# The convolution stage of a one-core kernel: own loads for small weights, a new filling of the half stages, the last norm in four pieces, variances without the aggregate instruction

## The edit

The weights of the composed step 1 and of the convolution are loaded from ScalarE's queue, with semaphores of their own; the first x comes in two halves, the second x and the edges before the other weights. The small weights' operations stand between those of the first statistics. NORM_FILL and STEP3_FILL spread the chunks over the half stages, and a chunk's product comes one half behind its transposition. The scaling of x for the residual (keep) is taken out of norm. Mean and variance are computed for a whole batch of tiles by six instructions on VectorE, in the place of one aggregate instruction per tile. The second norm of the last group is done in four pieces of two chunks. The sort steps are distributed anew.

```diff
-STEP3_FILL = ((0, 0, 0, 0, 0, 0, 0, 0), (2, 4, 2, 0, 0, 0, 0, 0), (2, 4, 2, 0, 0, 0, 0, 0), (2, 2, 2, 2, 0, 0, 0, 0))
-NORM_FILL = ((0, 2, 0, 2, 0, 2, 2, 0), (0, 0, 0, 3, 3, 3, 3, 4), (0, 0, 0, 3, 3, 3, 3, 4), (0, 0, 0, 0, 0, 2, 3, 3))
+STEP3_FILL = ((0,) * 8,) + ((2, 2, 2, 2, 0, 0, 0, 0),) * 3
+NORM_FILL = ((2, 1, 1, 1, 1, 1, 1, 0), (2,) * 8, (2,) * 8, (0, 0, 0, 0, 2, 2, 2, 2))
+KEEP_FILL = (2, 2, 2, 2, 0, 0, 0, 0)
 NORM_ORDER = tuple((kind, g, c) for kind, g in ((1, 0), (1, 1), (1, 2), (2, 0), (1, 3), (2, 1), (2, 2), (2, 3))
                    for c in range(CHUNKS))
-STEPS_AFTER = ((0, 2, 1, 1, 1, 2, 1, 0), (0, 4, 1, 1, 1, 4, 1, 0), (0, 4, 0, 4, 0, 4, 0, 0), (0, 1, 1, 1, 1, 1, 1, 0))
+STEPS_AFTER = ((0, 3, 0, 3, 0, 3, 0, 0), (0, 5, 0, 5, 0, 5, 0, 0), (0, 5, 0, 5, 0, 5, 0, 0), (0, 0, 1, 0, 1, 1, 1, 0))
...
+STATS1 = [(0, 0, 4), (0, 4, 8)] + [(g, 0, 8) for g in range(1, GROUPS)]
+STATS2 = [(g, 0, 8) for g in range(GROUPS - 1)] + [(GROUPS - 1, c, c + 2) for c in range(0, 8, 2)]
...
+            for h in range(2):
+                tiles = slice(h * TILES // 2, (h + 1) * TILES // 2)
+                sp.dma_start(x_first[:, tiles, :], x_groups[0][:, tiles, :]).then_inc(x_first_in[h], 16)
+            move_x(1, x_groups[1], x_in, False)
+            edge_rows = edge_index.rearrange("a (p f) -> a p f", p=P)
+            sp.dma_start(KA[:, :].bitcast(I32), edge_rows[0]).then_inc(S["edges_in"], 16)
+            sp.dma_start(KB[:, :].bitcast(I32), edge_rows[1]).then_inc(S["edges_in"], 16)
...
+            move_x(2, x_groups[2], x_in, False)
...
+            pe.wait_ge(S["comp_in"], 16 * N_COMP)
...
+            def transposes(count):
                 for n in islice(transposed, count):
                     transpose_chunk(n)
-                    if NORM_ORDER[n] not in ((1, 0, 0), (1, 2, 0), (1, 3, 0), (2, 2, 0), (2, 3, 0), (1, 1, 0)):
-                        use_chunk(next(used))
-            def last_chunk():
-                use_chunk(next(used))
-            norm_chunks(CHUNKS)
-            last_chunk()
+                    pending.append(n)
+            def use_pending(count=NORMS):
+                for _ in range(min(count, len(pending))):
+                    use_chunk(pending.pop(0))
+            for c in range(CHUNKS):
+                transposes(1)
+                if c == 1:
+                    pe.wait_ge(S["comp_dve"], 8)
+                if c:
+                    use_pending(1)
+            use_pending()
+            pe.wait_ge(S["conv_in"], 16 * N_CONV)
             for g in range(GROUPS):
                 chunks = iter(range(CHUNKS))
+                if g == 1:
+                    pe.wait_ge(S["weights_in"], 16 * N_WEIGHTS)
+                    pe.wait_ge(S["comp_dve"], 9)
                 for place in range(8):
                     conv_half(g, place // 2, place % 2)
-                    if place == 0 and g >= 2:
-                        last_chunk()
+                    use_pending()
                     for c in islice(chunks, STEP3_FILL[g][place]):
                         step3(g - 1, c)
-                    norm_chunks(NORM_FILL[g][place])
+                    transposes(NORM_FILL[g][place])
                 if g == 0:
-                    last_chunk()
-            last_chunk()
-            for c in range(CHUNKS):
+                    use_pending()
+            use_pending()
+            for c in range(6):
                 step3(GROUPS - 1, c)
-            norm_chunks(CHUNKS)
-            last_chunk()
+            transposes(2)
+            for c in range(6, CHUNKS):
+                step3(GROUPS - 1, c)
+            for _ in range(3):
+                use_pending(2)
+                transposes(2)
+            use_pending()
...
+            for dst, src in [
+                (cw1[:, :], w1.rearrange("a b c n -> (a b c) n")),
+                (cw1_blocks[:, :, :], w1.rearrange("a b (j k) n -> k (a b j) n", k=QUAD)),
+                (comp[:, 0, P:P + 1], b1.rearrange("a b c n -> n (a b c)")),
+            ]:
+                act.dma_start(dst, src, allow_slow_non_contiguous=True).then_inc(S["comp_in"], 16)
+            for dst, src in [(cw2[:, :, :], w2.rearrange("a b c n -> c (a b) n"))] + [
+                (cb2[QUAD * q:QUAD * (q + 1), :], b2.rearrange("a b c n -> n (a b c)")) for q in range(4)] + [
+                (w3_row, w3.rearrange("a b c n -> (a b n) c").to_broadcast([P, P])),
+                (w3_col[:, :], w3.rearrange("a b c n -> c (a b n)")),
+                (b3_in[:, 0:1], b3.rearrange("a b c n -> (a b c) n").to_broadcast([3, 1])),
+            ]:
+                act.dma_start(dst, src, allow_slow_non_contiguous=True).then_inc(S["conv_in"], 16)
             act.wait_ge(S["consts"], 10)
+            act.activation(std2[:, :], ones[:, 0:TILES], ACT.Sqrt)
...
-                if kind == 1:
-                    for t in range(TPC):
-                        tt = TPC * c + t
-                        last = act.activation(x_tile(g, tt), x_tile(g, tt), ACT.Identity,
-                                              scale=scale1x[g % 2][:, tt:tt + 1], bias=shift[:, tt:tt + 1])
-                    last.then_inc(S["xres_ready"], 1)
+            def keep(g, c):
+                for t in range(TPC):
+                    tt = TPC * c + t
+                    last = act.activation(x_tile(g, tt), x_tile(g, tt), ACT.Identity,
+                                          scale=scale1x[g % 2][:, tt:tt + 1], bias=shift1[g % 2][:, tt:tt + 1])
+                last.then_inc(S["xres_ready"], 1)
...
+            def root(std, parts, k, var, ready):
+                g, first, end = parts[k]
+                tiles = slice(first * TPC, end * TPC)
+                act.wait_ge(S[var], k + 1)
+                act.activation(std[:, tiles], std[:, tiles], ACT.Sqrt).then_inc(S[ready], 1)
...
+            def place_work(g, place):
+                pending_out()
+                first = sum(sum(row) for row in NORM_FILL[:g]) + CHUNKS + sum(NORM_FILL[g][:place])
+                for n in range(first, first + NORM_FILL[g][place]):
+                    copies(1)
+                    kind, h, c = NORM_ORDER[n]
                     if c < CHUNKS - 2:
-                        norm(n + 2)
-                    elif c == CHUNKS - 1 and (kind, g) in ((1, 2), (1, 3)):
-                        norm(n + 1)
-                        norm(n + 2)
-            def last_chunk():
-                chunk_out(next(out))
+                        norms(n + 3)
             def first_norms(kind, g):
-                for c in range(2):
-                    norm(norm_at[(kind, g, c)])
+                norms(norm_at[(kind, g, 0)] + 2)
             root1(0)
-            first_norms(1, 0)
-            norm_chunks(CHUNKS // 2)
+            norms(2)
             root1(1)
-            norm_chunks(CHUNKS // 2)
-            last_chunk()
+            for c in range(CHUNKS):
+                copies(1)
+                if c:
+                    pending_out(1)
+                norms(min(c + 3, CHUNKS))
+                if c == CHUNKS // 2:
+                    root1(2)
+            pending_out()
+            first_norms(1, 1)
             for g in range(GROUPS):
-                if g == 0:
-                    first_norms(1, 1)
-                if g >= 2:
-                    last_chunk()
-                for i in range(4):
-                    if i < 3:
+                for place in range(8):
+                    i = place // 2
+                    if place % 2 and i < 3:
                         rewrite(g, i)
-                    elif g < 2:
-                        root1(g + 2)
-                    if (g, i) == (3, 2):
-                        first_norms(2, 2)
-                    norm_chunks(NORM_FILL[g][2 * i + 1])
-                    if (g, i) == (0, 3):
-                        last_chunk()
-                    relu(g, i)
-                    if i == 0 and 1 <= g < 3:
-                        first_norms(1, g + 1)
-                    if i == 1 and g:
+                    if place == 4 and g:
                         root2(g - 1)
-                    if i < 3:
-                        norm_chunks(NORM_FILL[g][2 * i + 2])
-            last_chunk()
+                        first_norms(2, g - 1)
+                    place_work(g, place)
+                    if place % 2:
+                        relu(g, i)
+                    for c in range(KEEP_FILL[place]):
+                        keep(g, sum(KEEP_FILL[:place]) + c)
+                    if place == 4 and g < 2:
+                        root1(g + 3)
+                if g < 2:
+                    first_norms(1, g + 2)
+            pending_out()
             root2(GROUPS - 1)
-            first_norms(2, GROUPS - 1)
-            norm_chunks(CHUNKS)
-            last_chunk()
+            for k in range(GROUPS - 1, len(STATS2)):
+                norms(norm_at[(2, GROUPS - 1, 0)] + 2 * (k - GROUPS + 2))
+                copies(2)
+                if k + 1 < len(STATS2):
+                    root2(k + 1)
```

(158 more changed lines are left out.)

10 lines of the change are left out of this document (4 added, 6 removed).

## The program it belongs to

```python
def step1(A, i): # three such scans; step2 has a 3x3 kernel, step3 writes one channel at a time, 128 times
    Z = _conv(A, w1, 'VALID') + b1
    return (lax.dynamic_update_slice(A, Z, (0, 0, 0, i * EXPAND)), None)
# _L0_conv_ref: step1 x4, relu, step2 x4, relu, step3 x128, then + x
x = x + _L0_conv_ref(_ln_c(x), w1, b1, w2, b2, w3, b3)      # x: 16 x 32 x 32 x 128, float32
t = _to_tokens(x)                                          # 16 x 1024 tokens
t = t + _L0_ffn_ref(_ln_t(t), W_gat, att_src, att_dst, b_gat, ln_gamma, ln_beta, W1, b1, W2, b2, edge_index)
# _L0_ffn_ref: graph attention over 524288 edges and a self loop per token,
#   its scores pick 2 of 4 experts per token, each expert a two layer network
```

## The kernel as it stood

| | us |
|---|---|
| time, median of 3 runs | 2232.26 |
| lowest, highest | 2231.24, 2236.48 |
| the profiled execution's own time | 2230.75 |
| its span | 2229.1 |
| VectorE begins with x | 11.55 |
| VectorE begins the last group's residual | 572.46 |
| VectorE has the first list sorted | 619.3 |
| ScalarE ends the last node products' evacuation | 628.45 |
| VectorE begins to cut out the sources | 631.72 |
| GpSimd begins its first gather | 637.96 |
| PE, VectorE, ScalarE, GpSimd busy | 1092.5, 1745.4, 769.8, 1184.2 |

### One profiled run, no edit

One profiled execution on the slowest core, in us unless ns is written; L12 is line 12 of the kernel. 1 busy time (PEld: TensorE's weight loads), 2 busy tenths in 40 slices (PEclk: granted clock), 3 DMA queues, 4 the chain that ended last, 5 costly groups with the idle time before them and its releaser, 6 DMA issues. The chain is left out here.

```text
span 2229.1 us, 16984 instructions
## 1 busy us (share of the span) xinstructions
PE 1092.5 (49%) x4914; PEld 492.6 (22%) x4914; DVE 1745.4 (78%) x3440; ACT 769.8 (35%) x1289; POOL 1184.2 (53%) x1167
## 2 busy tenths in 40 slices
PE   2886887787678899301600243342424241514230
PEld 1223343333453333100200021111101110202110
DVE  5999999998649999999383555868595859586868
ACT  4663854635245555200300133222313132313220
POOL 2000000000047777777776777777777777777760
PEclk9898888888669999755855576666767575757665
DMA  8301121021345222211220233252524342425252
GB/s 290 135 1 38 39 8 39 1 8 38 46 43 100 73 73 71 54 14 41 76 45 13 42 100 124 74 165 62 167 73 156 80 160 67 160 68 168 63 140 70
DMA packets 142649, 177.40 MB, mean 80 GB/s; under 512 B 64154, under 2 KB 115292, under 8 KB 132956
## 3 DMA queue, kind: packets, MB, share of 16 engines
q1 hardware_dynamic: 86988, 88.84, 13.9%
q0 software_dynamic: 40768, 42.44, 11.3%
q10 hardware_dynamic: 14800, 45.04, 5.2%
HBM read 99.82 MB, written 76.40 MB: 79 GB/s over the span
## 5 line engine op out<-in xcount | busy, mean ns | idle before, releaser
L534 POOL DMA_INDIRECT KC<-node_dram,KB x1026 | 1052.2, 1026 | 937.5 <-DMA node_dram<-node_out 625.1
L757 PE MATMUL hidden_out<-XT,W 128*128 128x512 f32 x512 | 290.6, 675 | 554.9 <-ACT ARENA_A L977 554.0
L762 PE MATMUL hidden_out<-ARENA_A,W 128*128 128x512 f32 x512 | 267.3, 648 | 24.9 <-ACT ARENA_A L977 24.9
L977 ACT ACTIVATE ARENA_A<-hidden_out,b1c 128x512 f32<-128x512 f32 x256 | 174.2, 687 | 245.3 <-PE hidden_out L757 244.7
L757 PEld LDWEIGHTS hidden_out<-XT,W 128*128 128x128 f32 x512 | 98.5, 213 | 703.7 <-ACT ARENA_A L977 583.2
L1695 DVE TENSOR_TENSOR KB<-KC,MB 128x320 f32<-128x320 f32 x66 | 29.2, 483 | 193.6 <-DMA KC<-payload,slot_idx 193.0
L1052 ACT ACTIVATE TA<-KB 128x320 f32<-128x320 f32 x64 | 26.0, 438 | 432.9 <-DVE KB L1705 432.8
L980 ACT ACTIVATE ARENA_A<-hidden_out,b2c 128x512 f32<-128x512 f32 x128 | 87.9, 687 | 188.3 <-PE hidden_out L762 188.3
L1867 DVE SCALAR_TENSOR_TENSOR XG<-XT,KB,XG 128x128 f32<-128x128 f32 x512 | 144.1, 346 | 3.7
L1711 DVE TENSOR_TENSOR KA<-KC,TA 128x1280 f32<-128x1280 f32 x66 | 95.2, 1483 | 56.9 <-ACT TA L1052 55.9
L762 PEld LDWEIGHTS hidden_out<-ARENA_A,W 128*128 128x128 f32 x512 | 98.4, 207 | 183.2 <-ACT ARENA_A L977 103.7
(11 more groups left out here) (407 smaller groups left out, 2140.3 us busy)
## 6 DMA issues: line engine op xcount, KB each, us to landing
ye_dram<-ARENA_D ACTq DMA_DIRECT2D x32, 1024.0 KB, 4.0
XT<-ye_dram SPq DMA_DIRECT2D x32, 1024.0 KB, 13.0
KC<-node_dram,KB POOLq DMA_INDIRECT x1026, 2.5
payload<-XT SPq DMA_DIRECT2D x1, 11520.0 KB
payload<-KC SPq DMA_DIRECT2D x115, 90.0 KB, 1.9
XG<-x_dram SPq DMA_DIRECT2D x32, 256.0 KB, 10.8
out_dram<-XG ACTq DMA_DIRECT2D x32, 256.0 KB, 2.9
KA<-in_L_ffn_edge_index_dram SPq DMA_DIRECT2D x1, 2048.0 KB, 9.0
```

The costliest lines, as they stand in the source:

```text
L534: pool.indirect_dma_start(row_buf[h][:, t, :], None, node_dram, bass.IndirectOffsetOnAxis(ap=KB[:, col:col + 1].bitcast(I32), axis=0)).the ...
L757: last = pe.matmul(PF[i % 2][:, :], W1[:, m // 2, (m % 2) * P:(m % 2) * P + P], XT[:, n * CHUNK:(n + 1) * CHUNK], start=True, stop=True)
L762: last = pe.matmul(PF[i % 2][:, :], W2[:, 2 * m + kk, :], HH[:, 2 * m + kk, :], start=kk == 0, stop=kk == 1)
L977: act.activation(HH[:, m, :], PF[i % 2][:, :], ACT.Gelu, bias=b1c[:, m:m + 1]).then_inc(S["hid_out"], 1)
```

## Forecast, written ahead of the run

GpSimd's back-to-back gathers were taken as the bound, so their earlier start counts. Start 7, last residual 23, variances 6, evacuation 7, store 5 make 48 us, less 4 for new waits: 2232 - 44 = 2188 us, range 2172 to 2212.

## Measured

Run time stayed within half a per cent, down by 0.2%.

The kernel after takes 2229.07 us (median of 15 runs, 2222.54 to 2230.95), the kernel before 2232.8 us beside it (15 runs, 2230.89 to 2236.48). The ratio is 0.998, with a 95% interval of 0.9972 to 0.9988. So the change brings 3.7 us of the 44 us that were forecast, and the time lies outside the range.

The account below looks back on a forecast made before the run.

Parts of the forecast that it names:

- What bounds the kernel: GpSimd's gathers run back to back once begun, so an earlier start of them should pass through to the end.
- the convolution ends earlier: PE must reach the last residual about 50 us earlier for the moved sort steps to pay; its listed waits hold 68 us.
- The start and the tail: VectorE's start, 7 us; the keys' evacuation, 7 us; node_out stored long before, 5 us.
- 7 us for the start: Start of VectorE: x in halves and small weights between statistics save 7 us.
- 7 us for the evacuation: Keys' evacuation on VectorE, freed of the last norms, saves 7 us of its 10.3 us wait.
- 5 us for the store of node_out: node_out is stored long before, so the gathers follow the sources at once: 5 us.
- the allowance for new waits of VectorE: 4 us taken off for new waits at residuals and for GpSimd waiting for window indices after its first trip.
- the 23 us of wait at the last residual: VectorE's wait for step 3 of the last group, 23.0 us, counted as 23 us saved.
- forecast 6: On VectorE, batched variances replace 17.8 us by twelve batches of about 1 us, saving 6 us.
- the 19 sort steps moved behind the last residual: Nineteen VectorE sort steps, about 1.5 us each, move behind the last residual; pays only if PE is about 50 us earlier.
- its case for a slower kernel: PE isn't earlier, VectorE waits until 572 us, moved steps add 28 us, less 13 us saved: 2247 us; chance slower 0.07.

## Review

### Why the prediction was wrong

**What bounds the kernel: right.** The prediction said that GpSimd's gathers run back to back and that the end follows their start. In the kernel after with its waits filled with sort steps, GpSimd's first gather came 43.8 us earlier (590.7 and not 634.6 us) and the end 41.7 us. In that filled kernel, nine gathers taken out of a time in which GpSimd had nothing else to do cost 8.7 us, and nine more put into such a time brought 7.3 us, although VectorE then had its first window 5.3 us later. And 20.9 us more on VectorE, put ahead of the sorted list of the kernel after, cost 20 us (2249.3 against 2229.1 us).

**That the convolution ends earlier: right.** It was said to need to be some 50 us earlier at the last residual. The residual began at 527.4 us and not at 572.5, without a wait, and the last node products were out at 579.9 us and not at 628.5. Putting single parts back into the filled kernel cost 11.8 us for the loads, 19.4 us for the scaling of x and 4.9 us for the aggregate instruction; the four pieces of the last norm were worth nothing (-1.4 us, within the runs).

**The start and the tail: right.** The prediction gave 7 us for the start. VectorE's idle time until its first sort step fell from 23.1 to 13.5 us, 9.6 us. It gave 7 us for the evacuation and 5 us for the store of node_out, 12 us between the sorted list and the first gather. That stretch fell from 18.7 us (619.3 to 638.0) to 5.0 us (629.6 to 634.6), 13.7 us.

**The step that failed: the allowance for new waits of VectorE.** The sum took the 23 us of wait at the last residual as saved, and took off only 4 us for new waits at residuals and for GpSimd's wait for the window indices. Measured, VectorE's idle time until the sorted list rose from 59.2 to 74.9 us, while its busy time fell from 560.1 to 554.7 us (5.4 us, forecast 6). So the list came 10.3 us later, where the sum had it 36 us earlier. The wait at the last residual went, but new ones came: 9.9 us in the first residual, 7.3 and 7.6 us at the square roots of the second norm of the first two groups, 3.4 us in the second residual, 6.5 and 6.3 us at those of the last pieces. These six are 41 us, and GpSimd's wait for the indices was 5.6 us.

**A second size that was wrong: the 19 sort steps moved behind the last residual.** The prediction put them at about 1.5 us each, 28 us. The sort instructions ahead of the last residual add up to 401.6 us in the kernel before and 360.1 us in the kernel after, so the steps hold 41.5 us, 2.2 us each. The 28 us stood only in its case for a slower kernel; the sum had no term for them. The last residual began 45.1 us earlier, and almost all of this was spent again on the steps behind it; the last two of the new waits (12.8 us) stood there as well. The steps hold as much work as the six waits are long: with ten of them put back ahead of the last residual (25 us), and eight later ones done sooner, the waits were all but gone.

**The main cause of the measured outcome** is therefore that VectorE works off both the convolution's small pieces and the sort in program order, and the new order puts too few sort steps ahead of the pieces whose inputs come late. With nothing changed but the places of the same sort steps, the kernel took 2187.4 us and not 2229.1; 43.4 us of VectorE's idle time ahead of the sorted list were gone, and 41.7 us of the time. The page of the Trainium skill titled "DVE: scalar operands, raw-bit mode, write accounting and state across instructions" (section "Flops that outlive an instruction") calls the queue of this engine one in-order queue; the trace agrees, for VectorE waits 9.9 us until 143.8 us and takes none of the 120 sort steps that stand between this wait and the last residual.

**Where the 49 us of the convolution are.** In TensorE's wait for the sorted keys, 50.2 us. 40.6 us of useless matmuls, put ahead of the last node products, cut this wait to 11.3 us and left the time at 2229.0 us. Little of it reached GpSimd: the first gather is 3.4 us earlier, but GpSimd then waits 5.6 us for the window indices, which it didn't before, and its first window gather is 0.5 us earlier, at 651.7 us. The traces show no more gain than that, and their two spans differ by 0.2 us. Where the rest of the 3.7 us between the medians arises is left open.

**Why the prediction could not see it.** It read the waits of the kernel before as a list to strike off. But a wait of an engine with a fixed order is the difference of two times: when the engine gets there, and when the input does. The change moved both. For each residual I would have had to set the steps ahead of it against the new time of TensorE; the counts in the diff (8 and 4 steps ahead of the first residual, against 15 and 4) allowed that. The rule also holds the other way: with the old counts put into the new kernel it took 2239.3 us, as TensorE waited 105.4 us, and not 26.7, for norm chunks whose scales stood behind the extra steps.

### What to carry to other kernels

Where a long background job shares an engine with small pieces of another stage, cost a new schedule by that engine's idle time up to the end of the background job, piece by piece, and not by the waits that the old schedule had. Here a stage that ended 49 us earlier was worth 3.7 us until the engine that feeds the end used the time; the sign of it was a long wait of the faster engine directly behind the stage (50.2 us). Then fill: background steps ahead of each piece that waits, up to the wait and not beyond, and the same for an engine that waits for indices while it has independent transfers to issue (7.3 us here).

The section "Optimization Strategies" of the Trainium skill's page "Perfetto Trace Analysis" sets the goal, in general, of keeping the matmul engine as highly used as possible, and of optimizing the engines that it waits for. The first half does not carry over to this kernel, where the measurement decides: until 527.4 us the change raised TensorE's busy time from 393.1 to 417.6 us, and the time fell by 0.2%, while 40.6 us of added matmuls cost nothing. The second half does: TensorE's longest wait, 50.2 us, was for the keys that VectorE sorts, and it was VectorE's schedule that brought the gain.

### What the runs showed of the hardware

Loading all weights ahead of the first transposition held TensorE until 24.0 us in the kernel before. In the filled kernel with the old loads put back it held TensorE as long, and VectorE for 15.0 us inside its first statistics. With three small loads on ScalarE's queue and a semaphore of their own, VectorE took TensorE's first result at 9.5 us, beside the first x. Mean and variance of 32 tiles by six instructions took 1.0 us (32.81 to 33.81 us) and by 32 aggregate instructions 2.4 us (46.02 to 48.45 us). 45 matmuls of 128x512 in float32 with nothing between them are 90 records in the trace and took 40.6 us, 0.90 us per matmul and 0.45 us per record, at a mean granted clock of 0.95 (0.71 in the first 6.5 us, then 1.00, the 2.4 GHz level). I had sized them at 30 us from the experts' rows, which give 0.68 us on average for one record (512 records for 256 matmuls at line 757 of the kernel before, 290.6 us busy), and not for one matmul. One indirect gather of GpSimd took 0.94 us with 0.30 us to the next where they ran in a row (from 643.9 us in the kernel after).
